# Attention blocks as the stationary operand of the aggregation, denominators from columns of ones

## The edit

The stationary and moving operands of `aggregate` change places: an attention block's 128x128 part is stationary, and a tile of Y (256 columns) moves, with two columns of ones ahead of it, so that the product's first two columns are the sum over n. The result lies as 512 rows m in four banks, 258 columns each. VectorE takes the reciprocal of the sums from PSUM; ScalarE scales two banks and VectorE two into SBUF, eight transposes turn the result back into PSUM banks 0 and 1, and `add_x` reads it there. The additions of the blocks, the transposes of their sum, its reduction and the spread of its inverse are gone. The buffer ZS gets rows of 516 in place of 512 elements, so that the columns of ones have a place; the matmuls of aggregation and gram stand in a new order, and one residual addition (`add_kv(r, jr, 1, 1)`) stands earlier in VectorE's order. Aggregation waits for that addition.

```diff
--- before.py
+++ after.py
@@ -88,7 +88,8 @@
         CUR = [f[:, 2:4, :] for f in full]
         M = [f[:, 4:8, :] for f in full]
         XS = [sbuf(f"xs{s}", [P, 4, U], F32R) for s in range(2)]
-        ZS = [sbuf(f"zs{s}", [P, 8, U], F32R) for s in range(2)]
+        ZT = [sbuf(f"zt{s}", [P, 8, U + 4], F32R) for s in range(2)]
+        ZS = [t[:, :, 0:U] for t in ZT]
         VS = [sbuf(f"vs{s}", [P, 4, U], F32R) for s in range(2)]
         qk = [sbuf(f"qk{s}", [P, FT, 2]) for s in range(2)]
         qmax_col = [sbuf(f"qmax_col{s}", [P, 1]) for s in range(2)]
...
@@ -129,7 +129,8 @@
 
         HTH = [cut(t, 0, 2, nodes) for t in XS]
         HTL = [cut(t, 2, 4, nodes) for t in XS]
-        YTH = [[t[:, 1 + 2 * (n // 2), (n % 2) * nodes:(n % 2 + 1) * nodes] for n in range(FT)] for t in ZS]
+        YTHS = [[t[:, 1 + 2 * (n // 2), (n % 2) * (nodes + 2):(n % 2 + 1) * (nodes + 2)] for n in range(FT)] for t in ZT]
+        YTH = [[y[:, 2:nodes + 2] for y in ys] for ys in YTHS]
         YTL = [[t[:, 5 + 2 * (n // 2), (n % 2) * nodes:(n % 2 + 1) * nodes] for n in range(FT)] for t in ZS]
         NXH = [[t[:, u, :] for u in (0, 4)] for t in ZS]
         NXL = [[t[:, u, :] for u in (2, 6)] for t in ZS]
...
@@ -279,7 +277,14 @@
 
 
         def both_kinds(s, lo, e):
-            return ZS[s][:, 2 * lo + e // 2::4, (e % 2) * nodes:(e % 2 + 1) * nodes]
+            edge = 2 if e // 2 else 0
+            first = (e % 2) * (nodes + edge) + edge
+            return ZT[s][:, 2 * lo + e // 2::4, first:first + nodes]
+
+        def projected(s, kind, lo, part):
+            edge = 2 if part else 0
+            tile = ZT[s][:, 4 * kind + 2 * lo + part, 0:2 * (nodes + edge)]
+            return tile.rearrange("p (h c) -> p h c", h=2)[:, :, edge:nodes + edge]
 
         adj_nat = full[0][:, 2, :].rearrange("p (t m) -> p t m", m=nodes)
         adj_rhs = full[0][:, 3:5, 0:nodes + 2]
@@ -450,33 +455,31 @@
             def aggregate(s, j, tiles, jp=None):
 
                 if jp is not None:
-                    pe.wait_ge(res_ready[s], jp * 6 + 5)
+                    pe.wait_ge(res_ready[s], jp * 6 + 6)
                 for t in tiles:
+                    whole = slice(0, nodes + 2)
                     pe.wait_ge(ath_ready[s], j * 4 + (t + 1))
-                    for o, bank in enumerate((3, 0)):
-                        for y in (YTH, YTL):
-                            mm(psum[s][:, bank, :], y[s][t][:, o * P:(o + 1) * P], ATH[s][t],
-                               start=(t == 0 and y is YTH), stop=False)
+                    for m in range(FT):
+                        cols = slice(m * P, (m + 1) * P)
+                        mm(psum[s][:, m, whole], ATH[s][t][:, cols], YTHS[s][t], start=(t == 0), stop=False)
+                        mm(psum[s][:, m, 2:nodes + 2], ATH[s][t][:, cols], YTL[s][t], start=False, stop=False)
                     pe.wait_ge(atl_ready[s], j * 4 + (t + 1))
-                    for o, bank in enumerate((3, 0)):
-                        last = mm(psum[s][:, bank, :], YTH[s][t][:, o * P:(o + 1) * P], ATL[s][t],
-                                  start=False, stop=(t == FT - 1))
-                        if t == FT - 1:
-                            last.then_inc(agg_done[s], 1)
-
-            def softmax_sums(s, j):
-
-                pe.wait_ge(att_sum[s], j * 3 + 3)
-                for t in range(FT):
-                    last = flip(squares(psum[s][:, 2, :])[:, t, :], squares(ATT[s][0])[:, t, :])
-                last.then_inc(s_done[s], 1)
-
-            def sum_rows(s, j):
-
-                pe.wait_ge(smat_ready[s], j + 1)
-                for t in range(FT):
-                    last = flip(psum[s][:, 1, t * P:(t + 1) * P], squares(M[s][:, 3, :])[:, t, :])
-                last.then_inc(rb_done[s], 1)
+                    for m in range(FT):
+                        cols = slice(m * P, (m + 1) * P)
+                        last = mm(psum[s][:, m, whole], ATL[s][t][:, cols], YTHS[s][t], start=False,
+                                  stop=(t == FT - 1))
+                if FT - 1 in tiles:
+                    last.then_inc(agg_done[s], 1)
+
+            def turn_agg(s, j):
+
+                pe.wait_ge(agg_scaled[s], j * 2 + 2)
+                pe.wait_ge(scaled_ready[s], j * 2 + 2)
+                for o in range(NT):
+                    for m in range(FT):
+                        last = flip(psum[s][:, o, m * P:(m + 1) * P],
+                                    M[s][:, 1 + m // 2, (m % 2) * nodes + o * P:(m % 2) * nodes + (o + 1) * P])
+                    last.then_inc(agg_turned[s], 1)
 
 
             def transpose_x(s, j, l):
...
@@ -689,13 +691,9 @@
                 gram(s, js, l, 1, 0)
                 aggregate(r, jn, (0, 1), jr)
                 gram(s, js, l, 0, 1)
-                aggregate(r, jn, (2,))
-                gram(s, js, l, 1, 1, (0,))
-                softmax_sums(r, jn)
-                aggregate(r, jn, (3,))
-                gram(s, js, l, 1, 1, (1, 2))
-                sum_rows(r, jn)
-                gram(s, js, l, 1, 1, (3, 4, 5))
+                aggregate(r, jn, (2, 3))
+                gram(s, js, l, 1, 1)
+                turn_agg(r, jn)
                 values_head(s, l, 0)
                 values_tail(s, l, 0)
                 symmetrise(s, js, l, (0,))
@@ -793,10 +791,6 @@
                 run(M[s][:, 3, 0:P], qmax_col[s][:].to_broadcast([P, P]))
                 run(squares(M[s][:, 2, :]), qk[s][:, :, 1:2].to_broadcast([P, FT, P])).then_inc(kmat_ready[s], 1)
 
-            def spread_sums(s, j):
-                act.wait_ge(rsum_ready[s], j + 1)
-                run(squares(M[s][:, 3, :]), rsum[s][:].unsqueeze(2).to_broadcast([P, FT, P])).then_inc(smat_ready[s], 1)
-
             def spread_l(s, j, l):
                 act.wait_ge(rn_ready[s], j * 2 + (l + 1))
                 run(squares(M[s][:, 2, :])[:, 0:NT, :],
@@ -827,7 +821,7 @@
                     act.wait_ge(cols_exp[s], j + 1)
                     act.wait_ge(rows_exp[s], j * 2 + 1)
                 if t == 2:
-                    act.wait_ge(att_sum[s], j * 3 + 1)
+                    act.wait_ge(atl_ready[s], j * 4 + 2)
                 run(ATT[s][t], M[s][:, 1, :], scale=b_col[s][:, t:t + 1]).then_inc(btmp_ready[s], 1)
 
             def split_att(s, j, t):
@@ -836,14 +830,11 @@
                 act.wait_ge(att_ready[s], j * 4 + (t + 1))
                 run(ATH[s][t], ATT[s][t]).then_inc(ath_ready[s], 1)
 
-            def copy_agg(s, j):
-                for o, bank in enumerate((3, 0)):
-                    if o == 0:
-                        act.wait_ge(att_sum[s], j * 3 + 3)
-                    else:
-                        act.wait_ge(s_done[s], j + 1)
-                    act.wait_ge(agg_done[s], j * 2 + (o + 1))
-                    run(M[s][:, 1 + o, :], psum[s][:, bank, :]).then_inc(agg_copied[s], 1)
+            def scale_agg(s, j):
+                act.wait_ge(rsum_ready[s], j + 1)
+                for m in range(2):
+                    run(halves(M[s][:, 1, :])[:, m, :], psum[s][:, m, 2:nodes + 2],
+                        scale=rsum[s][:, m:m + 1]).then_inc(agg_scaled[s], 1)
 
             def shift_x(s, j):
                 act.wait_ge(xl_ready[s], j * 2 + 2)
@@ -854,7 +845,7 @@
 
                 for o in range(NT):
                     act.wait_ge(mean_ready[s], j * 2 + (o + 1))
-                    last = run(M[s][:, 1 + o, :], X[s][:, o, :], ACT.Square, scale=ROOT, bias=nmean[s][:, o:o + 1],
+                    last = run(M[s][:, 3 - 3 * o, :], X[s][:, o, :], ACT.Square, scale=ROOT, bias=nmean[s][:, o:o + 1],
                                accum_out=veps[s][:, o:o + 1])
                 last.then_inc(var_ready[s], 1)
 
@@ -881,8 +872,8 @@
 
             def split_z(s, j, l, kind, part):
                 act.wait_ge(z_done[s], j * 8 + (4 * l + 2 * kind + part + 1))
-                run(ZS[s][:, 4 * kind + part, :],
-                    psum[s][:, (3, 0, 1, 2)[2 * kind + part], :]).then_inc(zh_ready[s], 1)
+                run(projected(s, kind, 0, part),
+                    halves(psum[s][:, (3, 0, 1, 2)[2 * kind + part], :])).then_inc(zh_ready[s], 1)
 
             def double_xl(s, j, l):
                 for h in range(2):
...
@@ -1031,8 +1021,7 @@
                 if l:
                     split_x(s, js + 1)
                 shift_x(r, jn)
-                spread_sums(r, jn)
-                copy_agg(r, jn)
+                scale_agg(r, jn)
                 copy_gram(s, js, l, 1)
                 variances(r, jn)
                 shift_gram(s, js, l)
@@ -1152,6 +1141,14 @@
                         ins = low(lo[:, t, :], psum[1][:, t, :], hi[:, t, :])
                     ins.then_inc(prep_out, 1)
 
+            def sum_columns(s):
+
+                dve.wait_ge(ident_ready, 2)
+                for c in (0, nodes + 2):
+                    ins = ts(ZT[s][:, 1:4:2, c:c + 2], ident[:, 0:4].rearrange("p (a c) -> p a c", c=2), 0.0, 1.0,
+                             ALU.mult, ALU.add)
```

(64 more changed lines are left out.)

## What the kernel has to compute

```python
def _L0_gnn_ref(x, wq, wk, wm, bm):          # wm is adj, 256 x 256
    q = jnp.einsum('c,bcn->bn', wq, x)
    k = jnp.einsum('c,bcn->bn', wk, x)
    scores = q[:, None, :] + k[:, :, None]
    scores = jnp.where(scores > 0, scores, NEG_SLOPE * scores)
    att = jax.nn.softmax(scores, axis=-1)
    agg = jnp.einsum('bcn,bmn->bcm', x, att)
    out = jnp.einsum('oc,bcm->bom', wm, agg) + bm[None, :, None]
    return jax.nn.relu(out)

x = _layernorm(x + _L0_gnn_ref(x, L0_gnn_wq, L0_gnn_wk, adj, L0_gnn_bm), axis=-1)
x = _layernorm(x + _L1_gnn_ref(...), axis=-1)
x = _layernorm(x + _L2_gnn_ref(...), axis=-1)
x = _layernorm(x + _L3_gnn_ref(...), axis=-1)
```

## Where the time went without the edit

| | value |
|---|---|
| median time, 3 runs | 1944.07 us |
| profiled execution, its own time | 1944.16 us |
| its span in the profile | 1942.4 us |
| TensorE (PE) busy | 1916.1 us, 99%, 11260 matmuls |
| weight loads (PEld) busy | 1658.3 us, 85% |
| VectorE (DVE) busy | 1551.7 us, 80%, 4175 instructions |
| ScalarE (ACT) busy | 1289.1 us, 66%, 2524 instructions |
| chain that ended last | PE 94%, ACT 3%, DVE 2% |
| granted TensorE clock | 0.999 |
| aggregation matmuls, line 458, 128x512 | 512 of them, 140.5 us |
| aggregation matmuls, line 462, 128x512 | 256 of them, 79.0 us |

### Profiler output for the unedited kernel

The page is one execution under the profiler, slowest core; times in us unless marked ns, Lnnn a source line. Parts: engine busy times, 40 slices in busy tenths (PEclk is TensorE's granted clock), DMA queues, the critical chain, the costliest instruction groups (busy, mean ns, idle before and its releaser), DMA issues.

```text
span 1942.4 us, 30738 instructions
## 1 busy us (share of the span) xinstructions
PE 1916.1 (99%) x11260; PEld 1658.3 (85%) x11260; DVE 1551.7 (80%) x4175; ACT 1289.1 (66%) x2524; POOL 137.4 (7%) x199
## 2 busy tenths in 40 slices
PE   7999999999999999999999999999999999999998
PEld 6888888888888888888888888888888888888886
DVE  5678878888878888878888878888878887888886
ACT  5666757576675766757576675766667576675754
POOL 0000010100001000000100001000000100001010
PEclk9999999999999999999999999999999999999999
DMA  4100010010101001010000101000010000001000
GB/s 152 55 12 12 1 44 1 12 34 12 33 1 45 1 12 34 1 44 1 12 33 12 34 1 44 1 12 33 1 45 1 29 16 12 33 1 45 1 12 33
DMA packets 23671, 44.45 MB, mean 23 GB/s; under 512 B 2656, under 2 KB 2912, under 8 KB 23520
## 3 DMA queue, kind: packets, MB, share of 16 engines
q1 hardware_dynamic: 22672, 42.21, 6.4%
q10 hardware_dynamic: 848, 0.26, 0.1%
HBM read 25.70 MB, written 16.78 MB: 22 GB/s over the span
## 4 chain that ended last, share of the span: by engine, by line
PE 94%; ACT 3%; DVE 2%; issue 0%; DMA 0%; ACTq 0%; POOLq 0%; POOL 0%; DVEq 0%
PE psum L501 18%; PE psum L534 18%; PE psum L348 10%; PE psum L356 8%; PE psum L573 6%; PE psum L566 6%; PE psum L567 6%; PE psum L458 6%; PE psum L352 5%; PE psum L549 3%; PE psum L462 3%; PE psum L615 2%; ACT full L745 2%; PE psum L616 2%; PE psum L622 2%; ACT zs L745 1%
## 5 line engine op out<-in xcount | busy, mean ns | idle before, releaser
L534 PE MATMUL psum<-zs,xs 128*128 128x512 f32 x1024 | 287.0, 392 | 0.1
L745 ACT ACTIVATE zs<-psum 128x512 fp32r<-128x512 f32 (+1 forms) x456 | 230.5, 531 | 81.2 <-PE psum L356 38.9
L1100 DVE TENSOR_TENSOR zs<-psum,zs 128x512 fp32r<-128x512 f32 (+1 forms) x456 | 253.7, 608 | 23.2 <-ACT zs L745 23.0
L534 PEld LDWEIGHTS psum<-zs,xs 128*128 128x128 f32 x1024 | 192.2, 188 | 39.2 <-DVE zs L1100 0.3
L356 PE MATMUL psum<-ident,full 128*128 128x128 f32 x1348 | 197.0, 276 | 15.4 <-DMA full<-in_L_gnn_wk_dram 10.6
L356 PEld LDWEIGHTS psum<-ident,full 128*128 128x128 f32 x1348 | 153.7, 141 | 58.4 <-ACT full L745 20.2
L534 PE MATMUL psum<-zs,vs 128*128 128x512 f32 x512 | 158.0, 390 | 0.0
L745 ACT ACTIVATE full<-full,last_shift,last_rstd 128x512 f32<-128x512 f32 x63 | 48.0, 809 | 152.5 <-DVE last_shift L1212 148.0
L458 PE MATMUL psum<-vs,zs 128*128 128x512 f32 x512 | 140.5, 396 | 0.5 <-ACT vs L745 0.5
L348 PE MATMUL psum<-vs,zs 128*128 128x512 f32 x512 | 138.4, 392 | 0.7 <-ACT zs L745 0.7
L745 ACT ACTIVATE full<-psum 128x512 f32<-128x512 f32 x192 | 106.5, 587 | 48.3 <-PE psum L534 48.3
(11 more groups left out here) (196 smaller groups left out, 4736.6 us busy)
## 6 DMA issues: line engine op xcount, KB each, us to landing
full<-in_x_dram SPq DMA_DIRECT2D x32, 512.0 KB, 4.7
out_dram<-full SPq DMA_DIRECT2D x31, 512.0 KB, 3.0
full<-in_L_gnn_W_grav_dram SPq DMA_DIRECT2D x2, 1024.0 KB, 7.4
full<-in_L_gnn_W_O_dram SPq DMA_DIRECT2D x2, 1024.0 KB, 5.3
full<-in_L_gnn_W_V_dram SPq DMA_DIRECT2D x2, 1024.0 KB, 5.2
full<-in_L_gnn_W_lang_dram SPq DMA_DIRECT2D x2, 512.0 KB, 5.1
full<-in_L_gnn_W_lang_dram SPq DMA_DIRECT2D x1, 1024.0 KB, 5.2
out_dram<-full SPq DMA_DIRECT2D x2, 256.0 KB, 2.0
```

The source lines that it names most:

```text
L534: last = mm(bank, x[s][:, e, cols], both_kinds(s, lo, e), start=(part == 0 and n == 0), stop=(part == 1 and n == 5))
L745: return nc.scalar.activation(dst, src, func, **kw)
L1100: return tt(dst, src, plain(hi), ALU.subtract)
```

## Measured

| | before | after |
|---|---|---|
| median time | 1944.28 us (4 runs, 1943.87 to 1945.76) | 1955.32 us (4 runs, 1953.49 to 1956.55) |
| span of the profiled execution | 1942.4 us | 1954.7 us |

A forecast was written before the change was run, and what follows sets the result against it. It took TensorE's stream to bound the seams: +0.34 us for narrow matmuls less 0.1 for merged transposes, net +0.25, times 32 is +8 us, plus 1.5 us of waits, giving 1953.5 us, range 1949 to 1960.

The forecast's parts named there:

- narrow matmuls: In aggregation, 48 matmuls of 256 or 258 columns take 5.78 us against 5.44 for 24 wide ones: +0.34 us per element.
- The merged transposes and their wait: In each seam (slot with an aggregation), one transpose cluster instead of two saves 0.1 us; new waits cost 0.05 us.
- what it takes off VectorE and ScalarE lies off the path: In seams, TensorE sets the pace, so removing additions, reduction, two scalings and a spread from VectorE and ScalarE gains nothing.
- the residual chain afterwards starts no later: After aggregation in a seam, the residual chain was to start no later than before; no cost was given.
- TensorE busy for 27.69 of 27.78 us in one seam: Ground for TensorE setting the pace in seams; VectorE had almost 4 us free there and ScalarE 6.
- the new wait for the scaling: Before the eight transposes, about 1.1 us, covered by six gram matmuls of 1.36 us; 0.05 us per seam allowed.

The follow-up runs named there:

- the held chain: The changed kernel with one added VectorE instruction of about 0.7 us, a 128x512 maximum nobody reads, ahead of the residual addition: 1960.43 us, ratio to before 1.0072.
- small gaps: The kernel before with an unused 128-byte tensor per partition behind each of the two ZS buffers, rows unchanged: 1952.11 us, ratio 1.0034.

## Afterwards

### Why the prediction was right, and where its steps were not

**The main cause, as predicted: narrow matmuls.** The prediction said that half the columns cost more than half the time, +0.34 us for an element, less 0.1 for merging two clusters of transposes, +8 us in all. With each wide aggregation matmul halved in the kernel before and nothing else changed, it took 8.7 us more than before (1954.82 against 1946.08 us, ratio 1.0046). The distance between starts is 0.227 us at 512 columns and 0.119 at 256 or 258: two halves cost 0.011 us more than the whole, 24 times for each element, 0.27 us. The 0.34 was a little too large, since it took 0.120 from the adjacency product for the narrow distance.

The Trainium skill, "TensorE: Matmul & The Clock Gate", section "Back-to-back issue gap", gives N / 2.4 + 2.5 ns at the full clock for an isolated matmul, by which a split would cost 2.5 ns as an estimate. These traces have 11 ns, with a weight load beside every matmul; the measurement decides.

**The merged transposes and their wait, as predicted in kind.** The prediction took 0.1 us off a seam for one cluster in place of two, and allowed 0.05 for the wait for the scaling. The wait is listed nowhere, but the last two gram matmuls ahead of the transposes take 0.51 us (897.76 to 898.27) in place of 0.46. Against 0.109 us for a transpose and 0.23 for a wide matmul, the transposes, the waits beside them and the uneven starts behind each switch made 0.10 us in a seam before and 0.08 after, so the two terms nearly cancel.

**The step that failed: "what it takes off VectorE and ScalarE lies off the path" and "the residual chain afterwards starts no later".** It starts 0.55 us earlier against the value matmuls in half of the seams and 0.85 earlier in the others, and TensorE had been waiting for that chain. Values and transposes took 7.73 us in a seam before and 7.51 after. Since 0.09 us of the transposes' own cost now falls into this stretch, the waits that are gone are 0.31 us in a seam, 9 us in 30 seams. They do not show as idle time, because a wait of 0.1 us behind a matmul that counts as busy for 0.39 us is covered; they show in the distance between starts. The prediction called TensorE busy for 27.69 of 27.78 us in one seam; that window ends 5 us before the seam does, and the waits stand in those last 5 us, though a busy share would not have shown them there either. With a VectorE instruction of 0.7 us put ahead of the residual addition in the changed kernel, the addition started in half of the seams as late as before, and there the stretch went from 7.51 to 7.78 us; in the other half neither moved. The kernel took 1960.43 us, 5.1 more. The first seam lost a wait of another kind: 0.9 us for the last addition of attention blocks, listed before, is gone with the additions, and that seam is 1.3 us shorter.

**A cost that the prediction left out: slower wide matmuls, with the buffer's new rows.** It took the wide matmuls that the diff leaves alone to run as before. They stand 232.4 ns apart in gram instead of 226.7, and middle slots are 0.1 us longer. With only the rows padded, the kernel before took 10.0 us more (1956.06, ratio 1.0052); with the rows as they were and the buffers merely moved by 128 and 256 bytes, 6.0 us more (1952.11, 1.0034); moved by 512 bytes, it was the same (ratio 0.9995). So a move of the buffers is enough to slow them, without any change to a row. Whether the longer row adds something of its own is not shown: it also moves the rows inside a buffer, by 16 bytes each. In the changed kernel the cost is less than with the rows alone, since the 24 wide matmuls of the aggregation, which the padding slowed by 0.09 us a seam (2.8 us in all), are no longer there.

**A second cost left out: the start.** The prediction treated the new wait for the scaling as covered by gram matmuls. The start has no gram: there TensorE waited 2.2 us for the scaling, and the granted clock fell to 0.50 behind it. With these transposes moved behind 12 matmuls of weight preparation, the changed kernel took 1951.88 us instead of 1955.32, and in the traces the same stretch of the start took 9.59 us instead of 13.28, 3.7 us less.

**The sum.** The two profiled executions differ by 12.3 us. Of this the start's wait is 3.7 and a chance of the first matmuls 2.1, which no part of the change causes. The narrow matmuls of 30 seams are +8.3, the slower wide ones +9.4 (4.1 in the middle slots, 1.2 up to gram, 3.9 in gram, 0.2 in the last slot), the waits that are gone -9.2, the first seam -1.3 and the transposes -0.5. That makes +12.4. How the slower matmuls share out is partly argued: the 1.2 up to gram is put down to them because padding alone gave 0.9, and the middle slots hold the one slot named below. The prediction is right in its main term, which holds by the run with halved matmuls. That the time also came out within 2 us of 1953.5 is luck: left-out costs of about 13 us were met by left-out gains of about 10.

Open: one middle slot of the changed kernel is 1.0 us longer than its neighbours, with a listed wait of 0.7 us for VectorE's normalisation. It is the same slot, by 0.8 to 1.0 us, in the profiled executions of the changed kernel, of that with its transposes moved and of that with the held chain; what held VectorE there was not isolated. The kernel with halved matmuls has one such slot too, another one.

### What to carry to other kernels

Halving the moving side of a matmul is not free on a TensorE that never rests: multiply the distance between starts, not the columns. When an engine shows 99% busy, look for waits in the distances between starts too, since short ones are covered by the modelled length of the matmul ahead. And before a buffer's row is padded by a few elements, look at what else reads it and what lies behind it: here gram and the attention product kept their faster pace when a buffer moved by 512 bytes, and lost it when it moved by 128.

### What the runs showed of the hardware

- A float32r matmul of 512 columns started every 226.7 or every 232.4 ns depending on where its buffers lay: moving them by 128 bytes for each partition slowed it, by 512 did not. The Trainium skill, "SBUF — State Buffer", section "Specifications (TRN2)", speaks of lines of 16 bytes, which need two or more hits each for full bandwidth, and of a penalty for each cross to a new line. All these moves are multiples of 16 bytes and the rows are read contiguously, so by that rule none would cost. The traces show 6 ns a matmul for the move by 128 bytes. Layer three's matmuls stood at 232.5 ns in the kernel before already.
- The first matmuls of a launch had a chance of their own. The same 16 matmuls of the first weight product took 2.60 to 2.62 us to the next start in the kernel before, with small gaps, halved and in the held one, and 4.55 to 4.76 in the one with a 512-byte gap, with padded rows, in the changed one and with the transposes moved, with the granted clock printed as 1.00 each time. Here they are in the kernel before and in the one with the 512-byte gap, whose program and time are otherwise the same:

```profile
14.91 2.77 PE L379 MATMUL psum<-zs 128*128 128x512 f32 x16 [0.55 <-DVE zs L1100]
```

```profile
15.13 4.72 PE L383 MATMUL psum<-zs 128*128 128x512 f32 x16 [0.45 <-DVE zs L1104]
```

  Both values occur with either kernel, so 2.1 us of the 12.3 between the two profiled spans are of that kind and no work of the change. The ten runs with the 512-byte gap fall into two groups, 1944.10 to 1944.82 and 1946.37 to 1946.56 us, which would fit it, and the profiled one, with the slow first matmuls, is of the second. Among the 13 runs of before beside them the times spread from 1944.43 to 1947.21 us.
- One wait of 2.2 us cost TensorE 3.7 us in all (13.28 against 9.59 us for the same work), with the granted clock of 0.50 that followed.
